# Eight turns instead of four in the body of a graph network's engine loops

**Trace summary.** One profiled execution on the slowest core, in us unless ns is written; L12 is line 12 of the kernel. 1 busy time (PEld: TensorE's weight loads), 2 busy tenths in 40 slices (PEclk: granted clock), 3 DMA queues, 4 the chain that ended last, 5 costly groups with the idle time before them and its releaser, 6 DMA issues. The chain is left out here.

```text
span 5936.1 us, 127057 instructions
## 1 busy us (share of the span) xinstructions
PE 5110.7 (86%) x29532; PEld 3952.1 (67%) x29580; DVE 4231.4 (71%) x14434; ACT 3128.5 (53%) x6748; POOL 3978.3 (67%) x4641
## 2 busy tenths in 40 slices
PE   8889887877999788699998888859999989999676
PEld 6556566774655588667766666648888867777665
DVE  3577667774544377778877777648888878777788
ACT  5433336663444366545554443337777764444788
POOL 8687776665888688877733554556666658887444
PEclk9898897787999899899998777779999999999999
DMA  8567776663666666445543333223333325544775
GB/s 313 149 120 119 119 127 201 209 210 94 133 127 133 142 227 227 158 152 171 168 154 81 91 87 90 78 80 113 110 110 112 113 90 87 87 86 71 240 249 208
DMA packets 547950, 836.59 MB, mean 141 GB/s; under 512 B 200219, under 2 KB 298611, under 8 KB 544435
## 3 DMA queue, kind: packets, MB, share of 16 engines
q1 hardware_dynamic: 397235, 666.53, 35.7%
q0 software_dynamic: 150528, 167.91, 16.4%
HBM read 463.62 MB, written 369.33 MB: 140 GB/s over the span
## 5 line engine op out<-in xcount | busy, mean ns | idle before, releaser
L424 POOL DMA_INDIRECT agg<-summed,cidx x392 | 636.9, 1625 | 216.7 <-issue 109.1
L1294 POOL DMA_INDIRECT xg<-x,gidx x588 | 607.5, 1033 | 208.5 <-issue 167.2
L509 DVE TENSOR_TENSOR pr<-pf,ws 128x512 f32<-128x512 f32 x196 | 135.4, 691 | 481.4 <-ACT ws L552 248.3
L1305 POOL DMA_INDIRECT agg<-summed,cidx x196 | 315.8, 1611 | 81.7 <-issue 63.9
L1959 POOL DMA_INDIRECT agg<-new_a,cidx_a x196 | 193.8, 989 | 237.3 <-DVE new_a L2048 182.4
L1953 POOL DMA_INDIRECT old_a<-agg,cidx_a x196 | 188.3, 961 | 244.3 <-DMA agg<-new_a,cidx_a 108.2
L1473 ACT ACTIVATE ob<-po 128x416 f32<-128x416 f32 (+1 forms) x392 | 197.7, 504 | 292.5 <-PE po L1551 156.7
L629 PEld LDWEIGHTS pc<-ob,same 128*128 128x128 f32 x1960 | 278.3, 193 | 81.7 <-issue 76.8
L629 PE MATMUL pc<-ob,same 128*128 128x161 f32 x1960 | 302.2, 310 | 4.0 <-ACT summed L565 4.0
L607 PE MATMUL ph<-hs,wsb 64*128 64x512 f32 x392 | 238.8, 691 | 75.9 <-ACT ws L552 75.9
L1537 PE MATMUL ph<-esT,wsb 128*128 128x512 f32 x588 | 302.0, 595 | 2.2 <-DMA trow<-in_src_r 2.2
(11 more groups left out here) (365 smaller groups left out, 17738.0 us busy)
## 6 DMA issues: line engine op xcount, KB each, us to landing
ar_n<-agg SPq DMA_DIRECT2D x194, 322.0 KB, 4.1
agg<-zero SPq DMA_DIRECT2D x50, 768.0 KB
ar_n<-agg SPq DMA_DIRECT2D x97, 384.0 KB, 3.4
agg<-zero SPq DMA_DIRECT2D x50, 704.0 KB
ar_n<-agg SPq DMA_DIRECT2D x97, 352.0 KB, 3.3
agg<-zero_h SPq DMA_DIRECT2D x25, 1288.0 KB
agg<-zero SPq DMA_DIRECT2D x50, 644.0 KB
x<-xn_n SPq DMA_DIRECT2D x97, 324.0 KB, 2.3
```

What stands on the lines that cost most here:

```text
L424: pool.indirect_dma_start(agg, bass.IndirectOffsetOnAxis(ap=cidx[r][:, t:t + 1], axis=0), summed[u][:, t, :], None, compute_op=ALU.add).th ...
L1294: pool.indirect_dma_start(xg[s][r][:, t, 0:XR], None, x, bass.IndirectOffsetOnAxis(ap=gidx[s][r][:, t:t + 1], axis=0)).then_inc(gathered[r ...
L1305: pool.indirect_dma_start(agg, bass.IndirectOffsetOnAxis(ap=cidx[r][:, t:t + 1], axis=0), summed[u][:, t, :], None, compute_op=ALU.add).th ...
```

**Timings so far.**

- time, median of 3 runs: 5931.22 us (5923.86 to 5938.03)
- profiled execution: 5937.92 us, its span 5936.1 us
- busy: PE / DVE / ACT / POOL: 86% / 71% / 53% / 67%
- mean granted TensorE clock: 0.911 of full speed
- instructions in the trace: 127057
- DMA queue q8, instructions: 74 packets, 1.21 MB
- DMA queue q14, instructions: 113 packets, 0.93 MB

**Computes.**

```python
def layer3(x, edge_attr, edge_feature, src, dst):
    s, v = x[:, :64], x[:, 64:].reshape(N, 32, 3)
    skip_s, skip_v = s @ W_skip0, einsum('nmi,mk->nki', v, W_skip1)
    s, v = s @ W_nl0, einsum('nmi,mk->nki', v, W_nl1)
    sh1 = SQRT3 * edge_attr / norm(edge_attr)
    w0, w1, w2, w3, w4 = split(relu(edge_feature @ W_fc1) @ W_fc2)
    xs, xv = s[dst], v[dst]
    tp = concatenate([w0 * xs, w3 * einsum('emi,ei->em', xv, sh1), (w1 * xs) * sh1, w2 * xv, w4 * cross(xv, sh1)])
    agg = segment_sum(tp, src, num_segments=N) / DENOM
    out_s = agg[:, :96] @ W_out_s + skip_s
    out_v = einsum('nmi,mk->nki', agg_v, W_out_v) + skip_v
    return concatenate([silu(out_s[:, :64]), sigmoid(out_s[:, 64:96]) * out_v])
...
x = layernorm(x + layer0(x, ...))
x = layernorm(x + layer1(x, ...))
x = layernorm(x + layer2(x, ...))
x = layernorm(x + layer3(x, ...))
```

**Change tried.**

`pipeline` takes a `span`, the number of turns in the loop's body, apart from `ring`, the number of buffers. The edge stages and layer 2's node stage pass a span of eight and a head of 16 turns; the edge loops then make 4 trips, and the loop of layer 2's node stage 10. Buffers, steps, lags and waits stay as they are.

```diff
-def pipeline(eng, n, head, stages, ring=R):
-    tail = (n - 1) // ring * ring
+def pipeline(eng, n, head, stages, ring=R, span=None):
+    span = span or ring
+    tail = (n - 1) // span * span
...
     for m in range(head):
         at(m)
-    with eng.Fori(head // ring, tail // ring) as j:
-        for q in range(ring):
+    with eng.Fori(head // span, tail // span) as j:
+        for q in range(span):
             for lag, f in stages:
-                f(ring * j + (q - lag), (q - lag) % ring, j + (q - lag) // ring, P)
+                f(span * j + (q - lag), (q - lag) % ring, span // ring * j + (q - lag) // ring, P)
     for m in range(tail, n + max(lag for lag, f in stages)):
         at(m)
...
 def four_pipeline(eng, stages):
-    pipeline(eng, NC + 1, 2 * R, stages)
+    pipeline(eng, NC + 1, 4 * R, stages, R, 2 * R)
...
 def edge_pipeline(eng, stages):
-    pipeline(eng, NB, 3 * R, stages)
+    pipeline(eng, NB, 4 * R, stages, R, 2 * R)
```

**Outcome.** Run time stayed within half a per cent, up by 0.5%.

The changed kernel takes 5958.72 us (median of 5 runs, 5952.16 to 5959.94), the kernel before, with two further runs beside it, 5926.55 us (5 runs). The ratio is 1.005, with a 95% interval from 1.0036 to 1.0064: slower by 32 us, where 7 us less was forecast.

What follows compares the result with a forecast made beforehand. No stage was taken to wait for its loop as such, though layer 2's node stage feels a late engine; 5.5 us there, 1.3 in layer 3's edge stage, about 7 off 5931, gave 5924, rounded to 5925 us, range 5908 to 5954.

Steps and rivals of the forecast that it cites:

- 7 us less: Whole kernel: savings of 5.5 us in layer 2's node stage and 1.3 us in layer 3's edge stage, about 7 us.
- a cheaper jump: Edge stages of layers 0 and 1: GpSimd issues gathers and scatters almost without pause, so a cheaper jump gives nothing.
- A trip's end: Layer 2's node stage: each trip's end costs about 0.46 us; trips fall from 22 to 10, saving 5.5 us.
- 1.3 us more: Layer 3's edge stage: turn with jump 12.99 us, next 12.74; trips fall from 9 to 4, 5 x 0.25 saved.
- the way to the other side: Layer 2's node and layer 3's edge stage: eight-turn bodies fetched each trip, 14 x 3.3 = 46 us lost, near 5970 us.
- Half of its 46 us hidden: Same two stages: if half the 46 us fetch loss is hidden, the kernel ends at 5947 us.
- since the engines other than the slowest have slack: Engines other than the slowest: their slack makes the 46 us loss from repeated fetches possible but not likeliest.

**Why the prediction was wrong.**

The main cause of the measured loss is VectorE's loop in layer 2's node stage. With eight turns its body has 503 instructions instead of 262, does not stay in the engine, and is fetched again at every trip: the jump back takes 2.7 to 3.0 us instead of 0.24, and the stage grew from 920.6 to 947.6 us, 27 of the 32 us. Nine trips at full clock account for some 19 of these, at 2.1 us a trip; some 6 more go with TensorE's clock, which fell to half behind five of the nine pauses. With VectorE alone put back to four turns, in all stages, the kernel took 5927.1 us (0.9987 of before, interval 0.9978 to 0.9997); with VectorE alone at eight turns, in this stage alone, it took 5968.37 us (1.0064).

Point by point:

- That the edge stages of layers 0 and 1 gain nothing from a cheaper jump is not refuted. With eight turns in the edge stages alone the ratio to the kernel before is 1.0005 (0.9996 to 1.0015), for all four together.
- A trip's end in layer 2's node stage was to cost 0.46 us, so that 12 trips fewer save 5.5 us: the 0.46 holds over the whole loop of the kernel before (turns with the jump average 9.50 us, the others 9.05), and the size was about right, but for another kernel than the one measured: with the other engines at eight turns and VectorE at four, the node stage lost 4.4 us (920.6 to 916.2).
- Layer 3's edge stage was to give 1.3 us more, and 7 us were to go in all: the 0.25 us a trip behind the 1.3 was the difference of two turns that scatter by more. In the loop of the kernel before, the four places of a trip average 12.92, 12.88, 12.91 and 12.79 us, with single turns from 12.66 to 13.18, and no cost of the jump stands out. That the kernel with VectorE alone at four turns came out 7.3 us below the one before is near the 7 by luck: its layer 3 edge stage took 652.5 us in the profile against 647.2.
- That a body of eight turns might no longer stay in an engine, so that each trip begins with a fetch, was named as the way to the other side, and it is what happened. Its price, one landing of 3.3 us for each trip, was near: 2.7 to 3.0 us of gap, and a trip 2.8 us longer on average than two trips of four, with the saved jump already in it. The forecast multiplied this by 14 trips, but ten and four trips have nine and three jumps back, and it had no term for TensorE's clock. Half of its 46 us hidden gave 5947; measured were 5958.72.
- The step that failed is the one that set this aside, "since the engines other than the slowest have slack". A pause of VectorE in layer 2's node stage has no slack to fall into: behind one of them TensorE, GpSimd and ScalarE stood still for 2.2, 3.0 and 3.5 us, each waiting for a VectorE result, where the same steps had waited for under 0.5 us in the kernel before. The gap grew by some 2.5 us, and a trip by 2.1 us at full clock with the saved jump of 0.46 already in it, so the whole of it came through. The forecast had itself said that a turn there goes round between VectorE, GpSimd and TensorE. Slack there was in the edge stages: VectorE's body was fetched again in layers 0 and 3, with gaps of 2.8 and 3.6 to 4.0 us, and eight turns there moved the total by nothing that was measured; in layer 3 the turn behind the jump averaged 13.50 us, the others 13.00.
- What would have decided it is a count. The number of VectorE's instructions between two jumps was in the trace before, 262 for four turns; about twice that (503 in the event) was there to be compared with the longest VectorE body that ran without a fetch, 283 instructions in layer 1's node stage.

The Trainium skill (Runtime: NRT & Kernel Launch, section Instruction fetch mechanics) describes this: most engines hold 512 instructions and TensorE 2048, in blocks that are refilled in sequence. A taken branch whose target is no longer held waits, by the same section, for a DMA. The trace agrees on the wait, 2.7 to 3.0 us beside the packets on q14 (a queue that carries instructions), and on TensorE's larger store: its body of 1113 instructions went on 0.3 us after its jump. On the size it is the measurement that decides: VectorE's bodies of 400, 454, 463 and 503 instructions were fetched again although all are under 512, those of 358 and 362 were not. Whether it matters where a body begins was not varied.

**What to carry to other kernels.**

Before a loop is unrolled further, count for each engine the instructions between two jumps back in the trace, register and semaphore instructions among them, and compare with bodies that run without instruction packets; several packets on an instruction queue in every trip of a steady loop, with a gap of some us behind the jump, are the sign that a body is too long (a few packets without a gap were seen too: seven on q14 over the whole loop with VectorE at four turns). The engines' loops need not have the same number of turns: TensorE, ScalarE and GpSimd could take eight here, while VectorE, with the most instructions after TensorE, had to stay at four in this stage. A saved jump is worth what it costs on the round that binds (0.46 us here), and a fetch costs several times that (2.8 us a trip here, with the saved jump already taken off).

**What was not expected of the hardware.**

In the bodies measured here the limit for VectorE falls between 362 and 400 instructions, and on either side of it there is all or nothing: 0.24 us at a jump with 358 instructions, 2.8 to 3.2 us with 454. Only the jump of the engine whose body is too long pays; in the same loop of layer 2's node stage ScalarE, with 265 instructions, and GpSimd, with 208, went on after 0.18 and 0.22 us. The pause can cost twice: behind five of nine jumps TensorE, having stood still for some 2 us, was then granted half its clock (0.50 over 6.8 us in the longest case), and those trips took 0.8 to 2.7 us more than the others. The profile names the last semaphore as the releaser of such a pause (ScalarE's xn_n at 4205.53 us), while the record of the jump (4202.0 us) and the one behind it (4205.1 us) show that the sequencer had no instruction to run.
